# Token order of the query projection's source read and PSUM write, in a fused local-attention and scan kernel

**Trace summary.** How to read it: one execution, slowest core, us unless ns; L and a number is a source line. 1 busy time by engine, 2 the same in 40 slices (tenths; PEclk the granted TensorE clock), 3 DMA queues, 4 the chain that set the end, 5 groups by cost and what they waited for, 6 DMA issues and landing times.

```text
span 112.9 us, 3985 instructions; the slowest of 8 cores (112.1 to 112.9 us)
## 1 busy us (share of the span) xinstructions
PE 104.6 (93%) x1613; PEld 85.3 (76%) x1613; DVE 71.9 (64%) x181; ACT 64.9 (58%) x133; POOL 44.6 (40%) x53
## 2 busy tenths in 40 slices
PE   6999999699999989999989999899988999899970
PEld 6998668578788867777867878486966888579960
DVE  0256462456579688765665759887546878966870
ACT  0071877639745645778466668837363325693951
POOL 7008779612130538321303057330323007568840
PEclk9999999999999999999999999999999999999999
DMA  2852000431530025000440143221300000000033
GB/s 49 228 126 78 0 6 0 135 111 31 142 101 10 3 70 142 4 6 0 115 110 20 29 115 110 57 62 34 90 6 0 9 3 0 0 0 9 0 139 139
DMA packets 10164, 6.45 MB, mean 57 GB/s; under 512 B 1337, under 2 KB 9913, under 8 KB 10146
## 3 DMA queue, kind: packets, MB, share of 16 engines
q1 hardware_dynamic: 10002, 6.00, 19.3%
q10 hardware_dynamic: 144, 0.20, 0.7%
HBM read 1.36 MB, written 0.79 MB: 19 GB/s over the span
## 4 chain that ended last, share of the span: by engine, by line
PE 74%; ACT 7%; DVE 5%; issue 4%; DMA 4%; DVEq 2%; SPq 1%; POOL 1%; ACTq 0%
PE v_ps L478 9%; PE qt_ps L467 9%; PE op_ps L502 8%; PE score_ps L457 6%; PE pt_ps L489 5%; PE pt_ps L615 5%; PE job_ps L547 5%; PE op_ps L526 4%; PE scan_ps L601 4%; PE score_ps L601 4%; DMA v_sb<-v_tok 4%; ACT state L792 3%; PE qt_ps L512 2%; PE qt_ps L601 2%; PE scan_ps L547 2%
## 5 line engine op out<-in xcount | busy, mean ns | idle before, releaser
L1139 POOL TENSOR_TENSOR probs<-probs,mx 128x480 f32<-128x480 f32 (+1 forms) x17 | 16.0, 944 | 45.6 <-DVE mx L906 45.6
L900 DVE TENSOR_TENSOR probs<-score_ps,fixed_in 128x480 f32<-128x480 f32 (+1 forms) x17 | 10.6, 623 | 9.4 <-PE score_ps L457 9.4
L748 ACT ACTIVATE v_tok<-v_ps 120x512 f32<-120x512 f32 (+1 forms) x12 | 7.2, 597 | 9.6 <-PE v_ps L478 8.0
L478 PE MATMUL v_ps<-weights,xw 99*120 99x256 f32 (+1 forms) x48 | 12.5, 384 | 0.1
L739 ACT ACTIVATE q_sb<-qt_ps 128x256 f32<-128x256 f32 x16 | 6.1, 384 | 11.1 <-PE qt_ps L467 11.1
L467 PE MATMUL qt_ps<-xp,weights 99*128 99x128 f32 x64 | 12.0, 310 | 0.0
L502 PE MATMUL op_ps<-v_sb,pt_sb 128*32 128x66 f32 x480 | 10.1, 223 | 1.4 <-issue 0.9
L502 PEld LDWEIGHTS op_ps<-v_sb,pt_sb 128*32 128x32 f32 x480 | 7.7, 108 | 4.7 <-issue 4.1
L906 DVE TENSOR_REDUCE mx<-probs 128x8 f32<-128x480 f32 (+1 forms) x17 | 10.6, 623 | 0.5
L734 ACT ACTIVATE probs<-probs 128x480 f32<-128x480 f32 (+1 forms) x17 | 9.8, 577 | 1.8 <-POOL probs L1139 1.8
L457 PE MATMUL score_ps<-k_bd,q_sb 64*32 64x120 f32 x512 | 10.6, 270 | 0.0
(11 more groups left out here) (138 smaller groups left out, 212.2 us busy)
## 6 DMA issues: line engine op xcount, KB each, us to landing
v_sb<-v_tok SPq DMA_DIRECT2D x24, 123.8 KB, 2.6
out<-by_token SPq DMA_DIRECT2D x4, 192.0 KB, 1.9
v_sb<-v_tok SPq DMA_DIRECT2D x8, 82.5 KB
by_token<-in_x SPq DMA_DIRECT2D x1, 384.0 KB, 4.1
v_sb<-v_tok SPq DMA_DIRECT2D x8, 41.2 KB
weights<-in_weights SPq DMA_DIRECT2D x1, 297.0 KB
by_token<-in_x ACTq DMA_DIRECT2D x1, 192.0 KB, 3.5
by_token<-in_x SPq DMA_DIRECT2D x1, 192.0 KB, 3.7
```

Of the source, the lines that this page charges most:

```text
L478: done = nc.tensor.matmul(dst, xw[:, g % 2, 2 * pair + t, 0:KC * (r1 - r0)], wv.rearrange("c (j e d) -> c e j d", e=2, d=depth), start=Tru ...
L900: nc.vector.tensor_tensor(by_bank(probs[:, s % 2, heads_of(g), 0:NK], g), scores_of(g), by_bank(mask[:, heads_of(g)], g), ALU.add)\
L1139: nc.gpsimd.tensor_tensor(scores, scores, mx[:, s % 2, heads_of(g)].unsqueeze(2).broadcast_to(list(scores.shape)), ALU.subtract)\
```

**Timings so far.**

| | us |
|---|---|
| time, median of 3 runs | 114.22 (114.05 to 114.62) |
| time of the profiled execution | 114.42 |
| its span on the slowest core | 112.9 (all cores: 112.1 to 112.9) |
| TensorE busy | 104.6 (93%) |
| TensorE weight load busy | 85.3 (76%) |
| VectorE busy | 71.9 (64%) |
| ScalarE busy | 64.9 (58%) |
| GpSimd busy | 44.6 (40%) |
| matmuls of the queries (64 records) | 12.0 |
| granted TensorE clock, lowest and highest core | 0.992, 1.0 |

**Task.**

```
kv_in = local_window_kv(gn(x), 3)                       # [b,x,y,9,C+2]
q = einsum('bxyc,chd->bxyhd', gn(x), Wq) + bq
k = einsum('bxykc,chd->bxykhd', kv_in, Wk) + bk
v = einsum('bxykc,chd->bxykhd', kv_in, Wv) + bv
attn = softmax(einsum('bxyhd,bxykhd->bxyhk', q, k) / sqrt(32))
o = einsum('bxyhk,bxykhd->bxyhd', attn, v)
x = x + einsum('bxyhd,hdc->bxyc', o, Wo) + bo
# then x = x + scans of gn(x) with h = h @ A + Bv * x_t over rows, columns and the two diagonals
```

**Patch.** The query product reads its 128 tokens row by row, in four runs of 32 adjacent elements, where it read sixteen runs of 8. Its output pattern is permuted the same way, so that each token still lands at its block's place in the bank: 8 adjacent columns at a time, the next 8 lying 32 columns (128 bytes) on. What stands in the bank after it, and all that reads it, is as before, and so are the number of matmuls, their weights and their order.

```diff
                 pe.wait_ge(xp_ready, 2 * i + (1 if n < 2 else 2))
-                src = xp_img[i][:, 1 + BR * n:1 + BR * n + BR, 1:W + 1].rearrange("p r (b c) -> p b r c", c=BC)
+                src = xp_img[i][:, 1 + BR * n:1 + BR * n + BR, 1:W + 1].rearrange("p r (b c) -> p r b c", c=BC)
                 for hg in range(2):
-                    dst = qt_ps[:, QC * hg:QC * hg + QC].rearrange("p (b r c) -> p b r c", b=NB, c=BC)
+                    dst = qt_ps[:, QC * hg:QC * hg + QC].rearrange("p (b r c) -> p r b c", b=NB, c=BC)
                     done = nc.tensor.matmul(dst, wq[:, P * hg:P * hg + P], src, start=True, stop=True)
                 done.then_inc(q_done, 1)
```

**Estimate beforehand.** TensorE was taken to set the pace in the slots. About 14 ns off each of 58 query records takes 0.8 us off the chain (1.1 if all 19 go), less about 0.1 us for the write: 113.5 us, range 112.9 to 114.5.

**After the run.** New time over old: 0.9946, so faster.

| | before | after |
|---|---|---|
| time, median (lowest to highest) | 114.27 us, 8 runs (114.05 to 114.62) | 113.72 us, 8 runs (113.42 to 114.02) |
| ratio | | 0.9946, 95% interval 0.9927 to 0.9964 |
| span of the profiled execution, slowest core | 112.9 us | 112.2 us |
| TensorE busy | 104.6 us | 103.1 us |
| records of the queries, busy (64) | 12.0 us | 11.0 us |

The medians lie 0.55 us apart (0.48%); the ratio puts the gain at 0.54%, and its interval at 0.41 to 0.83 us. A few runs of the experiments came out 3 to 7% longer on a single core, and the times and ratios given leave these out.

The account below looks back on a forecast made before the run.

Parts of the forecast that it names:

- three quarters of the surcharge go, 14 ns a record: Query records' reads: with four runs for sixteen, about 14 of the 19 ns over the projection's record go.
- the weight load doesn't hide a gain: Query matmuls on TensorE: full-weight filler matmuls follow each other at about 113 ns, 15 ns less than the queries' 128.
- The 128 ns that the prediction gave the old step: Query matmuls on TensorE: the pace at which an extra 19 ns would put them, against the filler's 113 ns.
- about 58 of the 64 records lie on the path, and no new wait comes: Queries on the chain: 9% of the span, 10.2 us, is about 58 records; groups behind them only move up.
- some of the gain would be lost where other engines end the wait: Groups behind the queries: part of the gain is lost at such waits, as at the end; no size given.
- a small allowance for the write: Query product's write in 8-column pieces, 128 bytes apart: about 0.1 us allowed, as no row has such a write.
- the strongest way to the other side: Query write: PSUM breaks at twice the read's price; a record gains 38 ns, loses 14; 115.6 us, chance 0.15.

**Why the prediction was right in direction and size, and where its steps missed.**

The prediction was 113.5 us with a range of 112.9 to 114.5; measured were 113.72 us, 0.55 us under before (ratio 0.9946, 0.9927 to 0.9964). The gain forecast was 0.7 us.

**The main cause.** A query record took 292 ns where an equally long contiguous one took 273, because its sixteen source runs of 8 float32 started at odd elements. With the runs, their number and their order kept and only the start moved to an even column, the record took 274 ns and the kernel 113.69 us (ratio 0.9936). The change also gives 274 ns, since its four runs of 32 have only four odd starts. Its read half alone, with a contiguous write, made the same 274 ns and ratio 0.9945.

**Step: three quarters of the surcharge go, 14 ns a record.** Mis-sized, for a wrong reason: the prediction priced each break between runs, so that four breaks left a quarter. 18 of 19 ns went (292 to 274). The scores' own row, 264 ns with even runs of 10 and no surcharge, already spoke for the start and against the break; the prediction noted it, but used it only for the write. Call an element lone if the run has no other one in its aligned group of four (16 bytes). Odd starts with rows 34 elements apart cut the runs as 1, 4, 3 and 3, 4, 1 in turn, so that lone ones meet at about half of the junctions. Reading every second row, with as many lone elements but never two together, took 278 ns; so most of the price seems to lie where two lone elements meet, though that run also had another row step. The Trainium skill, "Advanced Engine Details and Errata", Memory Cachelines, says that SBUF has 16-byte cachelines and that at least two accesses in one are needed to absorb its latency. By that rule, the traces agree in direction: even starts leave no line with a single access and were free, and 128 single accesses 32 bytes apart took 398 ns. But sixteen single accesses that never met cost only 5 ns together.

**Step: the weight load doesn't hide a gain.** It held. The filler matmuls with full weights follow each other at about 113 ns, and the queries' own step fell from 129 to 112 ns (median from start to start within a strip's four), a strip from 0.70 to 0.64 us. So this pattern has little left to give: 112 ns is the filler's pace. The 128 ns that the prediction gave the old step isn't 113 plus 19, which is 132; it comes out of the projection's step, 109 ns, plus 19.

**Step: about 58 of the 64 records lie on the path, and no new wait comes.** This step failed. The count came from the share of the chain (9%), which tells that the records lie on the chain, not that the chain would shorten with them. Followed group by group, 0.63 us arrived at the last output transposes: ten strips of sixteen at 0.06 us, not fourteen and a half, and 0.05 us more at a wait for a load that differs from core to core. What the other six gained turned into waiting of TensorE. Strips 2 and 3 lost it at the first weighted values, which start 0.09 us after a load of values into SBUF has landed, on every core and in both kernels; what that load needs is computed ahead of these two strips' queries. Strips 4, 7 and 14 lost it at output projections. Behind strip 7 the projection waits for VectorE's normalized output, and this wait grew from 0.55 to 0.60 us. Strip 8 lost it ahead of a key product, 0.64 us behind the one before it where it had been 0.58; what ends that wait wasn't isolated. With the old pattern put back in strips 0, 3, 4, 7, 8 and 14 (24 of the 64 records slow again), the last transposes still came 0.60 us ahead of before, and the ratio was 0.9949, against 0.9946 with all sixteen. The prediction did say that some of the gain would be lost where other engines end the wait, but its sum put nothing for it.

**The two misses offset each other, by luck.** A record gave more than forecast, and fewer of them counted: 14 ns x 58 is 0.8 us, and 0.06 us x 10 is 0.6 us. That is why the time lay so near.

**Step: a small allowance for the write, and the strongest way to the other side, breaks in the PSUM write at twice the price of a read break, for 115.6 us.** The write costs nothing. With 128 single elements written, each 128 bytes from the one before, the record stayed at 274 ns and the ratio was 0.9964 (0.9941 to 0.9987). The Trainium skill, "PSUM — Partial Sum Buffer", Specifications (TRN2), says that any non-contiguous PSUM pattern slows matmuls significantly; for TensorE's float32 writes here, of pieces of 8 columns and of 1, the measurement differs, and it decides.

**Range and chances.** The measured gain, 0.54% by the ratio and 0.48% by the medians, lies on the line of 0.5% between faster and the same, and the forecast gave these 0.50 and 0.35.

**What to carry to other kernels.**

When a float32 matmul's record is longer than another of the same length and weight rows, look at where its source runs start before looking at how many there are: moving a border by one element, so that runs start evenly, gave the same as reordering the whole read. Layout work for tokens can be put on TensorE's write into PSUM, which was free here even for single float32 elements. And the share of a chain isn't what a shorter group gives back (here fourteen and a half strips of sixteen by the share, ten by the lead): follow the lead from group to group, and see at which waits it falls back.

**What the runs showed of the hardware that was not expected.**

- TensorE's float32 matmul records of 128 columns took 274 ns whether their writes into PSUM were contiguous, in pieces of 8 or one by one 128 bytes apart.
- Reads of 128 float32 from SBUF in runs of 8: 274 ns from an even element; from an odd one 292 ns with rows 34 elements apart, where lone elements meet, and 278 ns with rows 68 apart, where none do. 128 single ones, 32 bytes apart: 398 ns, about 1 ns each.
